# Cross-attention layer of a decoder: queries projected ahead of keys and values, three steps early

## The diff under test

In every step of layer 2, TensorE projects the queries of s+3 ahead of the keys and values of s+3. ScalarE squares the queries ahead of its copies of the new keys and values, and no longer behind its split of the probabilities. VectorE turns the queries' blocks ahead of the new values' low part, and no longer between the turns of the probabilities and of the keys.

```diff
@@ TensorE, step @@
                 if a == 1 and live(g, b, 3):
+                    project_q_heads(g, b)
+                if a == 1 and live(g, b, 3):
                     project_kv(1, g, b)
-                if a == 1 and live(g, b, 3):
-                    project_q_heads(g, b)
@@ ScalarE, step @@
                     high_outputs(1, s - 2, b - 2)
                 if a == 1 and live(g, b, 3):
+                    act.wait_ge(dve_tq, s + 4)
+                    need(act, dve_qms, s + 3)
+                    for h in range(HPG):
+                        x = act.activation(ps[:, B_T, h * HD:(h + 1) * HD], ps[:, B_P0, h * HD:(h + 1) * HD], ACT.Square,
+                                           accum_out=qss[:, h:h + 1])
+                    x.then_inc(act_q[1], 1)
+                if a == 1 and live(g, b, 3):
                     high_new_values(1, s + 3, b + 3)
@@
-                if a == 1 and live(g, b, 3):
-                    act.wait_ge(dve_tq, s + 4)
-                    need(act, dve_qms, s + 3)
-                    for h in range(HPG):
-                        x = act.activation(ps[:, B_T, h * HD:(h + 1) * HD], ps[:, B_P0, h * HD:(h + 1) * HD], ACT.Square,
-                                           accum_out=qss[:, h:h + 1])
-                    x.then_inc(act_q[1], 1)
@@ VectorE, step @@
                 if a == 1 and live(g, b, 3):
+                    turn_blocks_q(g, b)
                     low_new_values(1, s + 3, b + 3)
@@
                 if a == 1 and live(g, b, 3):
-                    turn_blocks_q(g, b)
                     turn_blocks_k(g, b)
```

## The program it belongs to

```python
def _L0_xattn_ref(latents, context, Wq, Wk, Wv, Wo, q_norm_w, k_norm_w):
    kv = jnp.concatenate([context, latents], axis=1)          # 256 keys
    q = (latents @ Wq).reshape(bsz, q_len, HEADS, HEAD_DIM).transpose(0, 2, 1, 3)      # 32 heads
    k = (kv @ Wk).reshape(bsz, kv_len, KV_HEADS, HEAD_DIM).transpose(0, 2, 1, 3)       # 8 heads
    v = (kv @ Wv).reshape(bsz, kv_len, KV_HEADS, HEAD_DIM).transpose(0, 2, 1, 3)
    q = rms_norm(q, q_norm_w)
    k = rms_norm(k, k_norm_w)
    ...
    scores = jnp.einsum('bhgqd,bhkd->bhgqk', qg, k) * scale
    probs = jax.nn.softmax(scores.astype(jnp.float32), axis=-1).astype(q.dtype)
    out = jnp.einsum('bhgqk,bhkd->bhgqd', probs, v)
    ...
    return out @ Wo

x = _layernorm(x + _L0_attn_ref(x, ...), axis=-1)
x = _layernorm(x + _L0_xattn_ref(x, ctx_4096, ...), axis=-1)
x = _layernorm(x + _L0_ffn_ref(x, ...), axis=-1)
```

## The kernel as it stood

| what | value |
|---|---|
| median of three runs | 1477.82 us |
| the profiled execution: its own time / its span | 1479.53 us / 1477.6 us |
| busy over the span: PE, VectorE, ScalarE, GpSimd | 1400.2, 1072.2, 844.1, 565.5 us |
| 1120 to 1200 us: PE busy of 80 us, granted clock | 78.41 us, 1.00 |
| 620 to 1330 us: PE idle ahead of L594, released by the low part of the outputs | 13.3 us, 8 waits |
| 620 to 1330 us: ScalarE's Square (L861) waiting for VectorE's qkT (L1078) | 99.2 us, 59 waits |
| one step of layer 2: the four Squares, first start to next instruction's start | 1040.66 to 1041.77 us |
| ScalarE's copies and squares of new keys and values, to VectorE's subtraction (L1059 through L972) | 1036.83 to 1038.05 us |
| VectorE's wait for GpSimd ahead of pT (L1069), same step | 0.31 us |
| VectorE's two woL subtractions, batch 1 of a group | 1.29 us |
| VectorE's two wqL subtractions, batch 4 of a group | 2.56 us |

### One profiled run, no edit

The page is one execution under the profiler, slowest core; times in us unless marked ns, Lnnn a source line. Parts: engine busy times, 40 slices in busy tenths (PEclk is TensorE's granted clock), DMA queues, the critical chain, the costliest instruction groups (busy, mean ns, idle before and its releaser), DMA issues.

```text
span 1477.6 us, 25664 instructions
## 1 busy us (share of the span) xinstructions
PE 1400.2 (95%) x7746; PEld 1199.1 (81%) x7746; DVE 1072.2 (73%) x1887; ACT 844.1 (57%) x2881; POOL 565.5 (38%) x898
## 2 busy tenths in 40 slices
PE   8999999999999997889999999999999999996898
PEld 6888888887888876778888888888888888885666
DVE  5777777777777767567777776777767777786877
ACT  4544445554545454456676666766666676664552
POOL 1313232323232234344344443544444444442454
PEclk9999999999999999989999999999999999998899
DMA  6232323233333343355766657666566675654001
GB/s 235 79 114 81 119 79 114 83 115 85 106 85 106 89 132 100 100 159 157 216 205 179 198 161 216 188 188 203 160 212 183 198 204 162 186 163 148 22 1 57
DMA packets 156424, 206.42 MB, mean 140 GB/s; under 512 B 17627, under 2 KB 114395, under 8 KB 154163
## 3 DMA queue, kind: packets, MB, share of 16 engines
q1 hardware_dynamic: 156339, 205.51, 47.1%
HBM read 129.42 MB, written 76.02 MB: 139 GB/s over the span
## 4 chain that ended last, share of the span: by engine, by line
PE 45%; issue 26%; DVE 11%; POOL 9%; ACT 5%; DMA 3%; SPq 1%; POOLq 0%; DVEq 0%; ACTq 0%
PE ps L594 11%; PE ps L519 10%; PE ps L479 9%; POOL pr L1314 6%; PE ps L579 5%; PE ps L553 5%; PE ps L699 2%; ACT pr L837 2%; POOL pr L1312 1%; DVE nmax L1114 1%; POOL wqL L1291 1%; DVE wqL L972 1%; POOL woL L1291 1%; DMA rawq<-in_wq 1%; DVE OL L972 1%
## 5 line engine op out<-in xcount | busy, mean ns | idle before, releaser
L1312 POOL TENSOR_TENSOR pr<-pr,rsum 128x128 f32<-128x128 f32 (+1 forms) x128 | 68.8, 538 | 693.8 <-DVE rsum L1040 693.8
L594 PE MATMUL ps<-woH,OH 128*128 128x512 f32 x512 | 207.4, 405 | 42.3 <-DVE OL L972 36.7
L837 ACT ACTIVATE pr<-ps,nbias,qsc 128x256 f32<-128x256 f32 x256 | 141.1, 561 | 118.5 <-DVE nbias L1119 118.5
L594 PE MATMUL ps<-woL,OH 128*128 128x512 f32 x512 | 203.6, 398 | 0.0
L594 PE MATMUL ps<-woH,OL 128*128 128x512 f32 x512 | 203.3, 397 | 0.0
L734 ACT ACTIVATE OH<-ps 128x512 fp32r<-128x512 f32 x128 | 76.8, 600 | 212.2 <-PE ps L579 212.1
L1314 POOL TENSOR_SCALAR pr<-pr,rsum 128x128 f32<-128x128 f32 (+1 forms) x384 | 181.6, 488 | 0.0
L1069 DVE STREAM_TRANSPOSE pT<-pr 128x512 f32<-128x512 f32 (+1 forms) x125 | 121.4, 971 | 64.0 <-POOL pr L1314 64.0
L594 PEld LDWEIGHTS ps<-woH,OH 128*128 128x128 f32 x512 | 98.2, 192 | 71.3 <-DVE OL L972 42.8
L519 PE MATMUL ps<-wkH,xH 128*128 128x256 f32 x512 | 150.2, 293 | 4.0 <-DVE wkL L972 2.7
L972 DVE TENSOR_TENSOR PL<-PT,PH 128x512 fp32r<-128x512 f32 x186 | 122.7, 685 | 32.7 <-ACT PH L734 32.6
(11 more groups left out here) (170 smaller groups left out, 4183.5 us busy)
## 6 DMA issues: line engine op xcount, KB each, us to landing
turned_p<-pT SPq DMA_DIRECT2D x244, 128.0 KB, 2.3
PT<-turned_p SPq DMA_DIRECT2D x61, 512.0 KB, 3.6
turned_qk<-qkT SPq DMA_DIRECT2D x256, 96.0 KB, 2.0
QKt<-turned_qk SPq DMA_DIRECT2D x64, 384.0 KB, 3.6
rawq<-in_wq SPq DMA_DIRECT2D x64, 256.0 KB, 3.4
rawko<-in_wo SPq DMA_DIRECT2D x16, 1024.0 KB, 7.6
turned_p<-pT SPq DMA_DIRECT2D x256, 64.0 KB, 1.8
PT<-turned_p SPq DMA_DIRECT2D x64, 256.0 KB, 2.7
```

Source lines behind the costliest of these rows:

```text
L594: mm = pe.matmul(ps[:, B_Y, :], l, r, start=h == 0 and i == 0, stop=h == HPG - 1 and i == 2)
L837: x = act.activation(pr[:, h, :].rearrange("p (j k r) -> p k j r", j=2, k=4), keys, ACT.Exp, bias=nbias[:, h:h + 1], scale=qsc[:, b % 2, h ...
L1312: pool.tensor_tensor(pr[:, 0, 0:n], pr[:, 0, 0:n], rsum[:, 0:1].to_broadcast([P, n]), ALU.mult)
```

## On the chip

The kernel now needs 6.4% more time.

The changed kernel takes 1572.16 us (median of 4 runs, 1571.47 to 1574.85) beside 1478.12 us for the kernel before: 94 us slower, a ratio of 1.0639 with a 95% interval of 1.0620 to 1.0657. The forecast was 1537 us, 1508 to 1560: the way was right and the size short.

What follows compares the result with a forecast made beforehand. TensorE bound the old kernel at 11.14 us a step; VectorE's round, grown to 11.71, would become the bound. Seven groups' 61 us plus 4 for the last made 65, taken as 59: 1537 us, range 1508 to 1560.

Steps and rivals of the forecast that it cites:

- the Squares move from nobody's path into the round: ScalarE, layer 2 step: Squares (1.11 us) now precede the key and value copies; VectorE's new-values subtraction comes 2.63 us later.
- the round at 11.71 us: VectorE's round per step: 9.99 + 2.63 - 0.60 - 0.31 = 11.71 us, 0.57 over TensorE's step.
- TensorE waits for the probabilities' low part: TensorE, each layer 2 step: waits for VectorE's low part because the round is 0.57 us over TensorE's step.
- TensorE's own move: TensorE, layer 2 step: matmuls stay the same, only their order changes; step stays 11.14 us.
- The weight splits of a group: Splits at batches 1 and 4 cost their length once slack is gone: 1.29 + 4.56 us a group.
- Batch 4: Query weights add 2.56 us, key and value weights about 2 with the wait for their high part.
- Batch 1: Weight split in a group's batch 1 adds 1.29 us.
- 8.7: Extra us per refilling group: 10.4 less the 1.7 that TensorE already waits there.
- 61: Extra us in all for seven refilling groups at about 8.7 us each.
- The last group: Last group of layer 2: some 4 us more, added to the seven groups' 61 for 65.
- some overlap should remain: Discount on the whole sum: 65 us of added time taken as 59.

## Review

### Why the prediction fell short

In the kernel before, one step of layer 2 took TensorE 11.14 us, and the round of VectorE and ScalarE through the same step (from row maxima to the end of the residual sum, waits included) 9.99 us. The change brought that round to 11.82 us, above TensorE's step. That is the main cause of the 94 us. By an estimate from these numbers, the 0.68 us by which a step is longer make some 43 us over 63 steps; the other 52 lie beside the ordinary step: at the weight splits, in the first steps and in the last group.

The longer round has two halves. TensorE now ends keys and values last, behind 2.75 us of query matmuls. All that hangs on them follows later: ScalarE's copies of keys and values, GpSimd's norm, VectorE's turns, and, only by VectorE's program order, the split of the probabilities that TensorE's next weighing of values needs. With this order alone the kernel took 1562.07 us, 11.66 us a step. And ScalarE's Squares of the queries (for their norm) stand in front of those copies; with the Squares alone put back the kernel took 1544.55 us, 11.34 us a step. Each half alone holds the step over 11.14 us, so that undoing one shows the other. With the Squares put back, though, the step was only 0.2 us too long, some 13 of the 66 us still lost; most of the rest lay at the weight splits. With the whole change kept and only the probabilities' turn and split moved ahead of the keys and values, ordinary steps took 11.2 us and TensorE's waits for the probabilities fell from 48.7 to 2.5 us.

Point by point (a group is 8 steps, batches 0 to 7; output weights are split at batch 1, the next group's other weights at batch 4):

- That the Squares move from nobody's path into the round was right. The forecast put the round at 11.71 us; it measured 11.82. Among the rest is a wait of 0.19 us that the sum hadn't: the turn of the keys now waits for GpSimd's norm of the keys.
- That TensorE waits for the probabilities' low part was right: 62 waits, 48.7 us in sum.
- The forecast took TensorE's own move as free, since its matmuls stay the same and "only their order changes". It is not: that order alone, with all other engines as before, cost 83 us. Its harm lies in what waits for the matmuls that now end last. In the changed kernel the Squares hide it: behind them the copies began 0.5 us after TensorE's end of keys and values (995.69 and 995.19 us in one step), so this step was wrong without showing in the round's length.
- The weight splits of a group were priced at their lengths in the trace of before. Batch 4 came out, 16.27 us forecast and 16.06 measured, but partly by luck: VectorE's query weights took 1.76 us instead of 2.56, and the split of the probabilities 2.34 instead of 1.25, as GpSimd's subtractions now ran beside it. Batch 1 did not: 13.00 forecast, 14.64 measured. Its two subtractions on VectorE were 0.69 us each before, when GpSimd's two came later; now both engines subtract at the same time, and one takes 1.48 us.
- Batch 5, forecast at 11.71 us, took 12.55 in the mean of six groups. In four of them TensorE's idle time behind batch 4 was followed by a lower granted clock (0.50 in each), the queries took 4.4 to 4.8 us and the batch 12.7 to 13.2; in the other two they took 3.0 us and the batch 11.82. Such a group thus cost 11.4 us more than before and not 8.7, 5.4 of them the eight longer steps; seven groups, of which the first cost 9.7, 78 instead of 61.
- The last group was put at 4 us and cost 9.9. About 3 of them are its batch 1, with the output weights. Another 4.4 are two steps in which VectorE also has 1.56 us of normalization (0.69 + 0.18 + 0.15 + 0.54): it lay hidden in the round's spare time before, with steps of 11.2 us; now they take 13.42.
- The first steps of layer 2, which run between the last ones of layer 1, were left out of the sum: 9.5 us. Queries and keys share one buffer on their way to memory, and the turn of the queries waits up to 3.3 us until the keys of the step before have been sent; now Squares, copies, norm and key turn all follow that wait, and query turn to query turn takes 8.7 to 8.9 us (612.23, 621.15, 629.81 us) instead of 5.6 to 5.9. That is 6.0 of the 9.5. The Squares' place isn't decisive here: layer 2's first row maxima came at 644.16 us, at 642.94 with the Squares put back, and at 650.18 with TensorE's order alone changed, against 634.64 before. Which link costs what stays open.
- The "some overlap should remain" that took 6 us off rested on no row, and it went the wrong way.

The step that failed is therefore the sizing of what lies beside the ordinary step. The forecast had 61 us for seven groups, 4 for the last one and nothing for the first steps, and took 6 off the 65. The trace has 78, 9.9 and 9.5, and 2 less at the end: 95 us. Of the 36 us that were missing, 17 are in the seven groups (some 6 by the round of 11.82 instead of 11.71, the rest mostly at batches 1 and 5), 9.5 in the first steps, 6 in the last group and 6 in the discount, less the 2 at the end. That weight splits and the last group pay once the round's spare 1.15 us are gone was shown by itself: in the kernel before, a second taking of the row maxima (1.2 us on VectorE) left the ordinary step at 11.15 us and still cost 42 us, nearly all at the weight splits (35 us in the seven groups) and in the last group (4.5). The first steps are not of this kind: with the second maxima layer 2 began at 634.24 us, no later than before.

One thing stays open. With the probabilities moved ahead the ordinary step is TensorE's again, but the kernel still took 1538.19 us. TensorE's waits for the next group's query weights were 30.4 us of that; no kernel in which TensorE takes keys and values first has such waits, so they go with its new order. The run doesn't separate the other parts.

### What to carry to other kernels

When two pieces of work of about the same length (here 2.75 and 2.86 us) swap places on the engine that bounds a pipeline, ask what hangs on the piece that now ends last, and follow the program order of the other engines behind it: work that doesn't need it may be queued there and carry the delay back. Compare the round of each other engine with the bound, not its busy share; VectorE was busy for 73% of the span, and its round had only 1.15 us to spare in 11.14. In this kernel that spare time took in the irregular steps (weight splits, last group), so that using it up cost 42 us there, though the ordinary step didn't grow.

### What the runs showed of the hardware

A subtraction of two tiles in SBUF on VectorE took twice as long when GpSimd ran the same kind at the same time. All instructions of VectorE and GpSimd on the tile woL, from 640 to 1440 us (count, then min/median/max in ns); the kernel before:

```profile
L972 DVE TENSOR_TENSOR woL<-rawko,woH x16: 682/686/693, 655.2 to 1294.3; 128x512 fp32r<-128x512 f32 x16
L1291 POOL TENSOR_TENSOR woL<-rawko,woH x16: 1271/1323/1428, 656.2 to 1296.1; 128x512 fp32r<-128x512 f32 x16
```

and the changed kernel, in which both run side by side:

```profile
L1291 POOL TENSOR_TENSOR woL<-rawko,woH x16: 1405/1680/1757, 664.2 to 1383.8; 128x512 fp32r<-128x512 f32 x16
L972 DVE TENSOR_TENSOR woL<-rawko,woH x16: 1174/1477/1784, 665.0 to 1384.3; 128x512 fp32r<-128x512 f32 x16
```

VectorE's median went from 0.69 to 1.48 us, GpSimd's from 1.32 to 1.68. The Trainium skill, page "GPSIMD Engine Reference", section "Key points", says that GpSimd shares its SBUF interfaces with VectorE and contends with VectorE's instructions that have two SBUF inputs; this trace agrees.

The cost need not grow with VectorE's instruction. In the kernel before, a subtraction of only 128x4 stood beside GpSimd's second one of woL and took 1.23 us, where it takes 0.16 in other steps; it ended with GpSimd's, at 658.85 and 658.82 us. The row maxima just ahead, whose one input is in PSUM, took their usual 1.22 us beside GpSimd's first.

```profile
656.16 2.66 POOL L1291 TENSOR_TENSOR woL<-rawko,woH 128x512 fp32r<-128x512 f32 x2 [2.64 <-ACT woH L734]
656.37 1.22 DVE L1114 TENSOR_REDUCE nmax<-ps 128x4 f32<-128x1024 f32 x1
657.62 1.23 DVE L1119 TENSOR_TENSOR nbias<-nmax,qsc 128x4 f32<-128x4 f32 x1
```

TensorE's clock after stalls: matmuls of the changed kernel behind batch 4 (timeline of TensorE), 512 columns each.

```profile
1114.73 0.50 PE L579 MATMUL ps<-PH,QH 128*128 128x512 f32 x1 [1.80 <-DVE PL L972]
...
1116.43 0.79 PE L579 MATMUL ps<-PH,QH 128*128 128x512 f32 x1 [0.72 <-DVE PL L972]
1117.03 0.63 PE L579 MATMUL ps<-PL,QH 128*128 128x512 f32 x1
...
1118.90 0.76 PE L479 MATMUL ps<-wqH,xH 128*128 128x512 f32 x1 [0.82 <-DVE wqL L972]
...
1122.42 0.39 PE L479 MATMUL ps<-wqH,xL 128*128 128x512 f32 x1
```

After idle times of 1.80 and 0.72 us the granted clock from 1116 to 1118 us was 0.50, which is 1.2 GHz, and a matmul took 0.63 us. A third idle time of 0.82 us followed, and from 1118 to 1121 us the clock was still 0.50; at 1122.42 us a matmul took 0.39 us again. The same place doesn't always end so: behind batch 4 of the last group that splits weights there, idle times of 1.79, 0.73 and 1.52 us left the granted clock at 1.00 (1322 to 1325 us). In the kernel before, stalls of 1.59 to 1.61 us ahead of the output projection, one in each of seven groups, left it at 1.00 too (the granted clock from 680 to 1330 us).
